# One step of a software pipeline with all its engine orders rewritten, two fewer small operations in it

### Which function is being tuned?

```python
for i in range(6):
    x = attn_layer(shift_tokens(x), Wqkv[i], q_scale[i], k_scale[i], Wo[i]) + x
    x = ffn_layer(shift_tokens(x), ln_g[i], ln_b[i], W1[i], b1[i], W2[i], b2[i]) + x

def attn_layer(x, Wqkv, qs, ksc, Wo):
    q, k, v = split(x @ Wqkv, 3)                  # 128 -> 3 * 1024, 16 heads of 64
    q, k = l2norm(q) * qs, l2norm(k) * ksc
    q = q * cos * scale + rotate_half(q) * sin * scale
    k = k * cos / scale + rotate_half(k) * sin / scale
    sim = einsum('bhwie,bhwje->bhwij', q, own and previous window of k) * 8.0
    attn = softmax(where(mask, -max, sim))
    return (attn @ v) @ Wo                        # 1024 -> 128

def ffn_layer(x, g, bln, W1, b1, W2, b2):
    a, gate = split(layernorm(x) * g + bln) @ W1 + b1
    return a * gelu(gate) @ W2 + b2               # 341 hidden
```

### Which lines change?

- TensorE's order in a step is new. The scores of a tile come in two blocks of four pairs of heads, in place of four blocks of two; the mask matmuls are a piece of their own ahead of them; the sums of values stay in two blocks, of which the first now follows the second block of scores directly. The transposes of the probabilities' and the values' second halves move into the following step.
- The orders of VectorE, ScalarE, GpSimd and the DMA queue are new as well. One of the four rotary tables for the next layer is scaled in each of four steps, in place of two in each of two steps, and that comes after the squares of k. Loads and splits of the next layer's weights come one step (splits on GpSimd: two steps) later.
- The factor 8 of the scores is in q's rotary table. The multiplication of q's inverse norms by 8 is gone, and so is its semaphore; the inverse norms of q have two buffers.
- The second half of a rotary multiplication is one operation with swapped halves in its access pattern, in place of two.
- The gate goes to bank 7, the linear part and the transposed normed rows to bank 6.

```diff
 z_norm = sem("z_norm")
-gate_ps = bank[6][:, 0:3 * P].rearrange("p (c t) -> p c t", t=P)
+fn_ps = bank[6][:, 3 * P:4 * P]
+lin_ps = bank[6][:, 0:3 * P].rearrange("p (c t) -> p c t", t=P)
 ffn_ps = bank[6][:, 0:P]
 xs_ps = bank[6][:, HALF - P - 1:HALF]
-fn_ps = bank[7][:, P:2 * P]
-lin_ps = bank[7][:, 0:3 * P].rearrange("p (c t) -> p c t", t=P)
+gate_ps = bank[7][:, 0:3 * P].rearrange("p (c t) -> p c t", t=P)
 wo_ps = bank[7][:, 3 * P:4 * P]
 turn_ps = (bank[2], bank[3])
...
     b, t = layer(g) % 2, g % NT
     m = src.shape[1] // DH
-    v4 = dst[:, 1, :].rearrange("p (h a d) -> p h a d", a=2, d=DH // 2)
     s4 = src.rearrange("p (h a d) -> p h a d", a=2, d=DH // 2)
+    swapped = bass.AP(tensor=s4.tensor, offset=s4[:, :, 1:2, :].offset, ap=[s4.ap[0], s4.ap[1], [-(DH // 2), 2], [1, DH // 2]])
     eng.tensor_tensor(heads(dst[:, 0, :]), heads(src),
                       tab[:, b, n, t, :].unsqueeze(1).to_broadcast([P, m, DH]), ALU.mult)
-    for a in range(2):
-        half = tab[:, b, n + 1, t, a * (DH // 2):(a + 1) * (DH // 2)]
-        i = eng.tensor_tensor(v4[:, :, a, :], s4[:, :, 1 - a, :],
-                              half.unsqueeze(1).to_broadcast([P, m, DH // 2]), ALU.mult)
+    i = eng.tensor_tensor(dst[:, 1, :].rearrange("p (h a d) -> p h a d", a=2, d=DH // 2), swapped,
+                          tab[:, b, n + 1, t, :].rearrange("p (a d) -> p a d", a=2).unsqueeze(1).to_broadcast([P, m, 2, DH // 2]),
+                          ALU.mult)
     return i
 with nc.Block() as block:
...
 load_rest(sp, 1)
 sp.wait_ge(halo_zero, 1)
 for s in STEPS:
-    if tile(s - 3):
-        wait_tile(sp, x_added, s - 3)
-        shift_rows(x1, s - 3, x1_shifted)
+    if tile(s - 1) and layer(s - 1) + 1 < DEPTH and (s - 1) % NT <= 2:
+        if (s - 1) % NT == 0:
+            load_scales(sp, layer(s - 1) + 1)
+        load_third(sp, layer(s - 1) + 1, (s - 1) % NT)
+    if tile(s):
+        place_values(s)
     if tile(s - 4) and (s - 4) % NT == NT - 1 and layer(s - 4) + 2 < DEPTH:
         wait_tile(sp, f_added, s - 4)
         load_rest(sp, layer(s - 4) + 2)
-    if tile(s) and layer(s) + 1 < DEPTH and s % NT <= 2:
-        if s % NT == 0:
-            load_scales(sp, layer(s) + 1)
-        load_third(sp, layer(s) + 1, s % NT)
-    if tile(s):
-        place_values(s)
+    if tile(s - 2):
+        wait_tile(sp, x_added, s - 2)
+        shift_rows(x1, s - 2, x1_shifted)
     if tile(s - 5) and s - 5 >= LAST:
         store(s - 5 - LAST)
 sp.wait_ge(out_stored, NT * 16)
...
 def _(pool):
     def inverse_norms(g, w):
         wait_tile(pool, ss_clamped[w], g)
-        wait_tile(pool, (qscale_ready, kn_ready)[w], g - 1)
-        nc.gpsimd.tensor_tensor(rn[:, w, :], ss[:, w, :], neghalf[:], ALU.pow).then_inc(rn_ready[w], 1)
+        wait_last(pool, (kn_ready, g - 1) if w else (exp_ready, g - 2))
+        to = rn_k[:] if w else rn_q[:, g % 2, :]
+        nc.gpsimd.tensor_tensor(to, ss[:, w, :], neghalf[:], ALU.pow).then_inc(rn_ready[w], 1)
     def rotate_k(g):
         wait_tile(pool, kn_ready, g)
...
     i.then_inc(tab_ready, 1)
     for s in STEPS:
+        if tile(s - 2) and layer(s - 2) + 1 < DEPTH and (s - 2) % NT >= 2:
+            low_part(pool, nc.gpsimd, layer(s - 2) + 1, (s - 2) % NT - 2)
         if tile(s - 1):
             rotate_k(s - 1)
         if tile(s - 4):
             rstd_of(pool, fmv, fve, frs, 1, f_aggr, f_var, f_rstd, s - 4 + 1)
         if tile(s - 1):
             inverse_norms(s - 1, 0)
-        if tile(s) and layer(s) + 1 < DEPTH and s % NT >= 2:
-            low_part(pool, nc.gpsimd, layer(s) + 1, s % NT - 2)
         if tile(s):
             inverse_norms(s, 1)
-        if tile(s - 5) and s - 5 >= LAST:
-            t = s - 5 - LAST
+        if tile(s - 4) and s - 4 >= LAST:
+            t = s - 4 - LAST
             rstd_of(pool, zmv[:, t], zve[:, t], zrs[:, t], 1, z_aggr, z_var, z_rstd, t + 1)
 @block.scalar
...
             wait_tile(act, tp_done[h], s - 1)
         for h in range(HEADS):
             i = nc.scalar.activation(prob[:, h, :], sim[:, h % 2, (h // 2) * KEYS:(h // 2 + 1) * KEYS], ACT.Exp,
-                                     bias=off[:, h:h + 1], scale=qsc[:, s % 2, h:h + 1])
+                                     bias=off[:, h:h + 1], scale=rn_q[:, s % 2, h:h + 1])
         i.then_inc(exp_ready, 1)
     for s in STEPS:
         if tile(s - 1):
+            read_k(s - 1, 0)
+        if tile(s - 1) and layer(s - 1) + 1 < DEPTH and 1 <= (s - 1) % NT <= 3:
+            high_part(act, layer(s - 1) + 1, (s - 1) % NT - 1)
+        if tile(s - 4):
+            affine(s - 4)
+        if tile(s - 1):
             read_k(s - 1, 1)
-        if tile(s) and layer(s) + 1 < DEPTH and 1 <= s % NT <= 3:
-            high_part(act, layer(s) + 1, s % NT - 1)
         if tile(s - 4):
             gelu(s - 4)
-        if tile(s):
+        if tile(s - 2):
+            read_probs(s - 2, 1)
+        if tile(s):
+            square_q(s, 0)
             square_q(s, 1)
-            square_q(s, 0)
         if tile(s - 1):
             exponentials(s - 1)
         if tile(s):
+            copy_v(s, 0)
             read_q(s, 0)
-            copy_v(s, 0)
+            copy_v(s, 1)
             read_q(s, 1)
         if tile(s - 1):
             read_probs(s - 1, 0)
-        if tile(s):
-            copy_v(s, 1)
-        if tile(s - 1):
-            read_probs(s - 1, 1)
-        if tile(s):
-            read_k(s, 0)
         if tile(s + 1):
             copy_k(s + 1, 0)
             copy_k(s + 1, 1)
-        if tile(s - 3):
-            affine(s - 3)
 @block.vector
 def _(dve):
...
 def rotate_q(g, h):
     wait_tile(dve, (q_done[0], q_squared[1])[h], g)
+    if h == 0 and g % NT == 0:
+        dve.wait_ge(tab_ready if g else tab_first, layer(g) + 1)
     wait_tile(dve, tq_done[h], g - 1)
     rotate(nc.vector, rot_q[:, :, h * HALF:(h + 1) * HALF], bank[h][:], g, 0).then_inc(q_rotated[h], 1)
 def scale_k(g):
     wait_tile(dve, rn_ready[1], g)
     k3 = heads(k_tok[:, g % 2, :])
-    nc.vector.tensor_tensor(k3, k3, rn[:, 1, :].unsqueeze(2).to_broadcast([P, HEADS, DH]),
+    nc.vector.tensor_tensor(k3, k3, rn_k[:].unsqueeze(2).to_broadcast([P, HEADS, DH]),
                             ALU.mult).then_inc(kn_ready, 1)
 def maxima(s):
...
 def offsets(s):
     wait_tile(dve, rn_ready[0], s)
     wait_tile(dve, exp_ready, s - 1)
-    nc.vector.tensor_scalar(qsc[:, s % 2, :], rn[:, 0, :], QK_SCALE, None, ALU.mult).then_inc(qscale_ready, 1)
     wait_tile(dve, max_ready, s)
-    wait_tile(dve, qscale_ready, s)
-    nc.vector.scalar_tensor_tensor(off[:], mx[:], -1.0, qsc[:, s % 2, :], ALU.mult, ALU.mult)\
+    nc.vector.scalar_tensor_tensor(off[:], mx[:], -1.0, rn_q[:, s % 2, :], ALU.mult, ALU.mult)\
         .then_inc(offset_ready, 1)
 def sums(s):
...
     wait_tile(dve, f_out, e)
     nc.vector.tensor_tensor(x_rows[:, e % NT, :], x1_rows[:, e % NT, :], ffn_ps, ALU.add).then_inc(f_added, 1)
+SHIFTED = (slice(DH, P), slice(1, P + 1)), (slice(0, DH), slice(0, P))
 def split_input(n):
     wait_tile(dve, x_turned, n)
     for h in range(2):
         wait_tile(dve, v_done[h], n - 2)
-    own, before = (slice(DH, P), slice(1, P + 1)), (slice(0, DH), slice(0, P))
-    for rows, cols in (own, before):
+    for rows, cols in SHIFTED:
         i = nc.vector.tensor_copy(xs_hi[rows, n % 2, :].bitcast(F32R), xs_ps[rows, cols])
     i.then_inc(xs_high, 1)
+def split_low(n):
     wait_tile(dve, xs_high, n)
-    for rows, cols in (own, before):
+    for rows, cols in SHIFTED:
         i = nc.vector.tensor_tensor(xs_lo[rows, n % 2, :].bitcast(F32R), xs_ps[rows, cols], xs_hi[rows, n % 2, :],
                                     ALU.subtract)
     i.then_inc(xs_split, 1)
...
         nc.vector.tensor_scalar(x_rows[:, t, :], x_rows[:, t, :], zmv[:, t, 0, 0:1], zrs[:, t, 0:1],
                                 ALU.subtract, ALU.mult).then_inc(z_norm, 1)
+    def scale_tables(t):
+        n = t % NT
+        if n == 0:
+            dve.wait_ge(qk_loaded, 16 * (layer(t) + 2))
+        i = scale_table(nc.vector, layer(t) + 1, n)
+        if n == 3:
+            i.then_inc(tab_ready, 1)
     for s in STEPS:
-        if tile(s - 6) and s - 6 >= LAST:
-            final_norm(s - 6 - LAST)
+        if tile(s - 5) and s - 5 >= LAST:
+            final_norm(s - 5 - LAST)
         if tile(s - 3):
+            normalise_values(s - 3, 0)
             normalise_values(s - 3, 1)
-            normalise_values(s - 3, 0)
-        if tile(s - 5):
-            add_ffn(s - 5)
-            if s - 5 >= LAST:
-                final_sum(s - 5 - LAST)
+        if tile(s):
+            split_input(s)
+        if tile(s - 4):
+            statistics(s - 4)
+        if tile(s):
+            split_low(s)
+        if tile(s - 1):
+            squared_norms(s - 1, 0)
         if tile(s - 3):
             read_values(s - 3, 1)
         if tile(s - 4):
-            statistics(s - 4)
-        if tile(s - 1):
-            squared_norms(s - 1, 0)
-        if tile(s):
```

(176 more changed lines are left out.)

### Where does the old version spend its time?

How to read it: one execution, slowest core, us unless ns; L and a number is a source line. 1 busy time by engine, 2 the same in 40 slices (tenths; PEclk the granted TensorE clock), 3 DMA queues, 4 the chain that set the end, 5 groups by cost and what they waited for, 6 DMA issues and landing times.

```text
span 652.1 us, 26117 instructions; the slowest of 8 cores (646.2 to 652.1 us)
## 1 busy us (share of the span) xinstructions
PE 579.8 (89%) x10715; PEld 458.4 (70%) x10721; DVE 519.0 (80%) x1104; ACT 503.6 (77%) x1121; POOL 467.6 (72%) x303
## 2 busy tenths in 40 slices
PE   3156678999999999999999999999999999999773
PEld 1035456677787888777777878887777777887662
DVE  6986557988888888889888888888898878889533
ACT  2513377778999988999889999889997889988710
POOL 2033778887798887788877988877888787787201
PEclk9758788999999999999999999999999999999976
DMA  7110333222333423332523324233325221212200
GB/s 235 52 32 15 95 90 100 68 69 69 102 83 91 126 54 101 95 101 70 137 68 102 85 85 129 54 101 94 100 71 137 67 62 42 61 50 60 72 8 14
DMA packets 42020, 52.96 MB, mean 81 GB/s; under 512 B 11312, under 2 KB 23472, under 8 KB 41904
## 3 DMA queue, kind: packets, MB, share of 16 engines
q1 hardware_dynamic: 40656, 50.64, 29.0%
q10 hardware_dynamic: 1248, 0.66, 0.4%
HBM read 19.30 MB, written 0.33 MB: 30 GB/s over the span
## 4 chain that ended last, share of the span: by engine, by line
PE 74%; POOL 7%; DVE 4%; issue 2%; ACT 2%; DMA 1%; POOLq 0%; DVEq 0%; ACTq 0%
PE bank L1091 19%; PE bank L1034 19%; PE bank L1139 9%; PE bank L1151 8%; PE sim L1128 7%; PE bank L1069 6%; PE bank L1167 3%; POOL rot_k L671 2%; POOL rot_k L667 1%; POOL rn L728 1%; PE bank L1146 1%; POOL rot_k L738 1%; PE sim L1116 1%; PE bank L1176 1%; PE bank L1175 1%
## 5 line engine op out<-in xcount | busy, mean ns | idle before, releaser
L728 POOL TENSOR_TENSOR rn<-ss,neghalf 128x16 f32<-128x16 f32 x60 | 174.3, 2904 | 36.4 <-DVE ss L875 34.8
L832 ACT ACTIVATE prob<-sim,off,qsc 128x64 f32<-128x64 f32 x480 | 145.1, 440 | 1.0 <-DVE off L899 0.5
L667 POOL TENSOR_TENSOR rot_k<-k_tok,tab 128x1024 f32<-128x1024 f32 x30 | 71.2, 2374 | 52.7 <-DVE k_tok L885 52.7
L873 DVE TENSOR_REDUCE ss<-sq 128x16 f32<-128x1024 f32 x60 | 73.1, 1219 | 33.0 <-ACT sq L796 28.0
L1091 PE MATMUL bank<-w_hi,xs_hi 128*128 128x512 f32 x180 | 87.7, 487 | 8.0 <-ACT sq L788 3.6
L671 POOL TENSOR_TENSOR rot_k<-k_tok,tab 128x512 f32<-128x512 f32 x60 | 75.7, 1287 | 0.0
L1091 PE MATMUL bank<-w_hi,xs_lo 128*128 128x512 f32 x180 | 74.5, 414 | 0.0
L1091 PE MATMUL bank<-w_lo,xs_hi 128*128 128x512 f32 x180 | 72.9, 405 | 0.0
L738 POOL TENSOR_TENSOR rot_k<-rot_k 128x1024 f32<-128x1024 f32 x30 | 70.9, 2365 | 2.4
L1034 PE MATMUL bank<-turn_sb,rot_q 128*128 128x128 f32 x480 | 63.3, 276 | 0.6 <-DVE oT L920 0.6
L1139 PE MATMUL bank<-wo_sb,oT 128*128 128x128 f32 x480 | 62.4, 283 | 0.9 <-issue 0.9
(11 more groups left out here) (154 smaller groups left out, 1307.1 us busy)
## 6 DMA issues: line engine op xcount, KB each, us to landing
v_win<-v_tok SPq DMA_DIRECT2D x180, 128.0 KB, 2.6
w_whole<-wqkv SPq DMA_DIRECT2D x18, 512.0 KB, 4.9
v_win<-v_tok SPq DMA_DIRECT2D x108, 64.0 KB, 2.1
wo_sb<-wo SPq DMA_DIRECT2D x6, 512.0 KB, 5.6
w_sb<-w SPq DMA_DIRECT2D x6, 384.0 KB, 5.9
w_sb<-w2b SPq DMA_DIRECT2D x6, 192.0 KB, 5.9
x<-x SPq DMA_DIRECT2D x30, 31.8 KB
qk_sb<-qk_rows SPq DMA_DIRECT2D x6, 128.0 KB, 5.1
```

The lines of the kernel that those rows point to most:

```text
L667: eng.tensor_tensor(heads(dst[:, 0, :]), heads(src), tab[:, b, n, t, :].unsqueeze(1).to_broadcast([P, m, DH]), ALU.mult)
L728: nc.gpsimd.tensor_tensor(rn[:, w, :], ss[:, w, :], neghalf[:], ALU.pow).then_inc(rn_ready[w], 1)
L832: i = nc.scalar.activation(prob[:, h, :], sim[:, h % 2, (h // 2) * KEYS:(h // 2 + 1) * KEYS], ACT.Exp, bias=off[:, h:h + 1], scale=qsc[:, ...
L873: nc.vector.tensor_reduce(ss[:, w, :], heads(sq[:]), AX, ALU.add).then_inc(ss_ready[w], 1)
```

### What were the times without the change?

| what | value |
|---|---|
| time, median of 3 runs | 653.97 us (652.64 to 701.63) |
| profiled execution, time | 653.96 us |
| span of the slowest core in it | 652.1 us (the eight: 646.2 to 652.1) |
| TensorE busy (matmul) | 579.8 us, 89% of the span |
| VectorE busy | 519.0 us, 80% |
| ScalarE busy | 503.6 us, 77% |
| GpSimd busy | 467.6 us, 72% |
| chain that ended last, TensorE's share | 74% |

### What did the forecast say?

The prediction took TensorE to bound the layers. From 654 us it took 11 us for cheaper exits from small matmuls and 3 us for the drain, giving about 640 us, between 628 and 655 us in 8 of 10 cases.

### What happened to the run time?

Run time went down by 0.76%.

| what | before | after |
|---|---|---|
| time, median of 11 runs | 652.35 us | 648.67 us |
| ratio after to before | | 0.9924 (95% interval 0.9909 to 0.9938) |
| spans of the eight cores in the profiled execution | 646.2 to 652.1 us | 641.7 to 646.9 us |
| TensorE busy, slowest core | 579.8 us | 565.7 us |
| VectorE busy, slowest core | 519.0 us | 542.3 us |

The account below looks back on a forecast made before the run.

Parts of the forecast that it names:

- 3 us for the drain: At the kernel's end, the last additions come a step earlier, estimated to save some 3 us.
- TensorE bounds the layers: From 120 to 600 us TensorE is busy 476.4 of 480 us, so its own list's cost counts.
- Two cheaper exits, 0.36 us a step: In TensorE's list, exits from small matmuls to full-size pieces fall from six to four, saving 0.36 us a step, 11 us.
- Small stalls in some steps: TensorE stalls a little at the transposes of k and of the probabilities in some steps; no size given.
- they give slack only: Off TensorE's path, operations removed from other engines, and exponentials no longer awaiting q's squares, were counted as no time saved.
- The rotation of k comes late behind the split: Late rotation delays k's transpose; TensorE waits 0.7 us or more every step, costing 21 us, kernel about 661 us.

### Why was the prediction wrong?

The forecast was 640 us, 14 us less, from 11 us for two cheaper places in TensorE's list and 3 us for the drain. The measured time is 648.67 us against 652.35 us, ratio 0.9924. The direction was right, the size was not. A step below is the time from one of VectorE's maxima of the scores to the next; there are 29, and in 15 of them GpSimd splits a third of the next layer's weights into high and low parts.

**The main cause of the outcome.** TensorE's list became 0.67 us a step shorter, but in the 15 split steps 0.6 us or more were lost again to a clash between GpSimd and VectorE. The new order puts GpSimd's split of the weights (128x1024, 2.35 us) on top of VectorE's offsets of the exponentials (128x16). The offsets then take about 0.8 us in place of 0.175 us, ending 0.03 us after the split, and exponentials and TensorE are late by as much: 17.8 us for such a step, 17.18 us for the others. With 12 of the 15 splits replaced by a power of 128x13 of the same 2.4 us in the same place, the offsets took 0.18 us, those steps 17.19 us (median), and the kernel 0.9839 of the time before, in place of 0.9924. With a power of one column it was 0.9852, which is the same within the intervals. So it is not that GpSimd was busy, but what it did.

**"TensorE bounds the layers"**: right for before (476.4 of 480 us busy) and for the steps without a split after. In the split steps it is the chain from the split over offsets, exponentials and ScalarE's copies.

**"Two cheaper exits, 0.36 us a step"**: the mechanism was right, the term was mis-sized. A piece behind small matmuls costs 0.15 to 0.19 us more, and six such surcharges became three that can be seen, not four: the transpose of the input behind the sums of values costs the same 0.21 us as in its old place. (Before, it fell on the transposed normed rows, a projection of q, gate, linear, the output projection and a projection of v; after, on a projection of q, a transpose of values and the output projection.) With some hundredths elsewhere the step fell by 0.67 us, which is 16.8 us in 25 steps. Cutting the scores back into four blocks put gate and linear from 0.67 to 0.86 us each and the steps to 17.93 us, the kernel to 1.0108 of the time before. The Trainium skill (TensorEngine Tiling (Array Packing), Key Properties) says that a change of tiling mode drains TensorE. The way out of the 64-row pieces agrees with it, 0.67 against 0.86 us for the same six matmuls; on the way into them no extra time shows (0.39 us for 32 small matmuls that follow full-size work, 0.79 us for 64).

**"Small stalls in some steps", at no cost in the sum**: this is the step that failed. The prediction named the transposes of k and of the probabilities, but took nothing off for them. The stalls came in the split steps, before the transposes of the probabilities, and cost 14 x 0.61 = 8.5 us in steps 4 to 28, nearly as much as all that the sum had for the TensorE side. With it failed "they give slack only", said of the exponentials, which no longer wait for the squares of q. Before, the offsets ended 2.2 us ahead of the exponentials; after the change the exponentials wait for them, and whatever holds the offsets holds the step.

**"The rotation of k comes late behind the split" as the way to the other side**: the right operation, the wrong victim. The rotation starts late only because VectorE's offsets and its scaling of k, ahead of it, do. With the split cut into four operations the rotation did become a wait: TensorE waited 7.5 us in all for it, in place of 0.5 us, and the split steps took 18.1 us.

**"3 us for the drain"**: wrong in sign. Step 29 and the time behind the last maxima together went from 60.5 to 63.9 us (medians of eight cores). In the last 52 us of core 0 TensorE waited 2.6 us for the normalised values (`o_tok`) and 2.2 us for the exponentials (`prob`) after the change, and 1.1 us and nothing for them before. Merging the blocks of scores is not what does it: with that alone, in the kernel before, the two stretches took 59.4 us. Which of the other moves does wasn't tried.

A part of it is TensorE's clock. Before, it stayed at 2.4 GHz on all cores until 18 us or more behind the last maxima. After, it fell to 1.2 GHz within step 29 on five of the eight cores (step 29 takes 18.8 to 19.6 us there, 17.9 us on the other three, 16.8 to 16.9 us before), and on the others 6 to 8 us behind the last maxima. Stretches of the kernel after, core 1, and of the kernel before, core 0 (the figure behind the five busy times is the granted clock, 0.50 for 1.2 GHz):

```profile
583.20:590.70 7.50, 5.70 (x156) 4.55 (x140) 7.16 (x13) 6.74 (x19) 3.21 (x4) 1.00 0.04 8
590.70:597.50 6.80, 6.11 (x28) 5.56 (x28) 5.10 (x7) 2.28 (x4) 6.64 (x5) 0.50 0.15 37
607.70:627.50 19.80, 14.60 (x339) 12.19 (x338) 12.63 (x35) 10.30 (x26) 1.46 (x4) 1.00 0.14 36
```

Ahead of the fall TensorE was busy 5.70 of 7.50 us.

**What would have been luck.** Without most of the clash the number would have been met nearly: 0.9839 and 0.9852 of 652.35 us are 641.8 and 642.7 us. But two of its terms are off by 6 us or more each and cancel: the end is 3.4 us dearer in place of 3 us cheaper, and a step gains 0.67 us in place of 0.36 us, 16.8 us in place of 9 us in 25 steps.

The clash could have been read before the change. In the kernel before, VectorE's clamp of the squared norms (128x16) takes 0.175 us alone and up to 2.35 us beside GpSimd's last addition of the rotated k. It also met the tail of the weight split itself in most split steps, core 0:

```profile
298.66 2.38 POOL L140 TENSOR_TENSOR w_lo<-w_whole,w_hi 128x1024 fp32r<-128x1024 f32 x1
300.64 0.43 DVE L875 TENSOR_SCALAR ss<-ss 128x16 f32<-128x16 f32 x1
```

The split ends at 301.04 us, the clamp at 301.07 us. That was the sign that a 128x16 operation's place beside the split counts. The Trainium skill (SBUF — State Buffer, Who interferes with whom) says that a VectorE instruction with two SBUF inputs and a GpSimd instruction that reads SBUF contend for the same ports, that a VectorE instruction in a mode that uses two ports contends with GpSimd too, and that the first to issue holds them for its whole instruction while the other is blocked. The traces agree for the split (offsets 0.79 us, ended with it) and for the clamp: with the split moved ahead of the inverse norms of k it held the clamp for 2.33 us, and the kernel took 1.0091 of the time before. The maxima, a reduction from PSUM, kept their 1.21 us. They differ in one case: beside GpSimd's power, which reads SBUF as well, offsets kept 0.18 us.

**The single longer steps, in part open.** One step of several layers is 0.2 to 3.6 us longer than the others of its kind, also without the split; the step from 228.91 us of core 1 takes 20.15 us. TensorE is idle there from 234.15 to 235.62 us with no releaser in the trace, and right behind it at 1.2 GHz:

```profile
235.70:239.10 3.40, 3.40 (x14) 3.01 (x14) 3.02 (x6) 1.01 (x3) 3.32 (x2) 0.50 0.00 0
```

In that stretch a projection takes 1.42 us in place of 0.70 and 20 transposing matmuls 3.25 us in place of 2.34. In the kernel after, four of the eight cores have one step of over 20 us between steps 4 and 28, and each of these has such a fall of the clock; no other of these steps has one. What the idle time waits for was not tried, but the traces point at the loading of instructions. On the slowest core of the eight profiled executions TensorE is idle for over 0.45 us with no releaser 15 times from 120 to 600 us, and each time ends 2.3 to 2.7 us after a packet of the DMA queue for instructions (q8) began; here the packet runs from 233.01 to 234.06 us.

### What carries over to other kernels?

When the order of one engine's list changes, look at which VectorE operation on SBUF now stands beside a long GpSimd operation on data: a 0.2 us operation on the critical chain can last as long as the rest of that GpSimd operation. Moving it is no cure unless the new place is free of such operations too, and cutting it up makes both engines take turns. When a change removes a wait, ask which wait is next in that place: it may be one that had room before. On TensorE, count the places where full-size work follows small-tile work, read their price from the same piece in both surroundings, and count the pipeline's drain by the waits in it and by the clock that TensorE has there, not by the number of steps.

### What did the runs show of the hardware?

- VectorE's 128x16 operations on SBUF that began beside GpSimd's 128x1024 subtraction, or beside a rotation or an addition of k, ended just after it: 0.79 us (offsets) and 2.33 us (clamp) in place of 0.175 us. All 352 such operations over 0.3 us on the eight cores of the kernel after ended 0.03 to 0.04 us after one of these.
- A GpSimd power of 128x13, 2.42 us long, held nothing up: offsets 0.18 us, the scaling of k (128x1024) 1.22 us.
- Four subtractions of 128x256 took 2.79 us together beside a VectorE multiplication of 128x1024 that lasted 1.81 us, or 3.86 us beside one of 1.21 us; one subtraction of 128x1024 took 2.35 us.
- Six full-size matmuls took 0.67 us behind full-size work and 0.86 us behind 64-row ones.
- TensorE was idle for 1.47 us with no releaser, and its clock then fell from 2.4 to 1.2 GHz: a projection took 1.42 us in place of 0.70 us.
